# Carried sums and node merge in one stage with eight row buffers, and a second mixing with three pairs at work

## What was changed

`carry_tops` and `merge0` become one stage. Eight buffers of gathered rows replace two. The gathers from `sums` and those from `carries` have semaphores of their own, and the first eight pairs' gathers from `sums` are asked for right behind the four gathers of the carried sums; only those from `carries` wait for the store. The arithmetic of a pair and its order on VectorE stay.

In `mix1_keys`, `qk` and `v` have three buffers instead of two; `pkv` and `pcs` in PSUM, and the statistics, two instead of one. Tiles are turned straight from `g.u`, without a copy by ScalarE. The loop is written out for all 13 pairs. The scaling of pair n now stands in step n+1, its q in step n+2, the key-value product in step n+2, and its adding in step n+3.

```diff
-def carry_tops(nc, g, o):
+def merge0(nc, g, a):
+    HI, TB = 32, 8
+    o = g.o0
+        tb = r.sbuf("tb", [P, TB, 2, 2, SUM0])
...
+                def sums(n):
+                    done(pool, "merged", n - TB)
+                    for t in range(2):
+                        pool.indirect_dma_start(out=tb[:, n % TB, 0, t, :], out_offset=None, in_=o.sums[:, :],
...
+                def overs(n):
+                    for t in range(2):
+                        pool.indirect_dma_start(out=tb[:, n % TB, 1, t, :], out_offset=None, in_=o.carries[:, :],
...
+                for n in range(TB):
+                    sums(n)
+                pool.wait_ge(stored, 16)
+                for n in range(PAIRS):
+                    overs(n)
+                    if 2 <= n < PAIRS - TB + 2:
+                        sums(n + TB - 2)
...
-            carry_tops(nc, g, g.o0)
             merge0(nc, g, a)
```

```diff
-        un = r.sbuf("un", [P, 2, D])
-        qk = r.sbuf("qk", [P, 2, 2, 2, D])
-        v = r.sbuf("v", [P, 2, 2, D])
+        qk = r.sbuf("qk", [P, 3, 2, 2, D])
+        v = r.sbuf("v", [P, 3, 2, D])
-        pkv = r.psum("pkv", [P, KD, D])
-        pcs = r.psum("pcs", [P, KD])
+        pkv = [r.psum(f"pkv{s}", [P, KD, D]) for s in range(2)]
+        pcs = [r.psum(f"pcs{s}", [P, KD]) for s in range(2)]
...
+            @block.tensor
...
+                for n in range(PAIRS + 2):
+                    if within(n + 1):
+                        turn(n + 1)
+                    if within(n):
+                        project(n)
+                    if within(n - 2):
...
+                for n in range(PAIRS + 1):
+                    if within(n + 1):
+                        take(n + 1)
+                    if within(n - 1):
+                        norm(n - 1)
+                    if within(n):
+                        square(n)
...
-                pair_steps(dve, step, 0, 2)
...
+                for n in range(PAIRS + 3):
+                    if within(n - 2):
+                        keep(n - 2)
+                    if within(n - 1):
+                        scale(n - 1)
+                    if within(n):
+                        centre(n)
+                    if within(n - 3):
+                        add(n - 3)
```

More of the change, by code:

```diff
@@ L1823, in _, with done @@
                 ring_steps(dve, step, EP, ATTR - 1, WEIGH, LOOP0, RING0)
-def carry_tops(nc, g, o):
-    HI = 32
-    with Room(nc, "ct") as r:
+def merge0(nc, g, a):
+    HI, TB = 32, 8
+    o = g.o0
+    with Room(nc, "m0") as r:
+        tb = r.sbuf("tb", [P, TB, 2, 2, SUM0])
+        top = r.sbuf("top", [P, 2, 2, H0])
+        gap = r.sbuf("gap", [P, 2, 2, 2, H0])
+        fall = r.sbuf("fall", [P, 2, 2, 2, H0])
+        rden = r.sbuf("rden", [P, 2, 2, H0])
+        res = r.sbuf("res", [P, 2, 2, D])
+        bias = r.sbuf("bias", [P, D])
+        loaded = r.sem("loaded")
+        ld_sum, ld_over = r.sems("ld_sum", TB), r.sems("ld_over", TB)
+        m = {n: r.sem(n) for n in ("gaps_ready", "fell", "merged", "xdone")}
+        step_h, step_m, step_x = (r.sem(n) for n in ("step_h", "step_m", "step_x"))
+        def done(eng, name, n):
+            if n >= 0:
+                eng.wait_ge(m[name], n + 1)
         rows_ = r.sbuf("rows", [ORDERED, CUT, SUM0])
@@ L1851, in _ @@
                                             in_offset=bass.IndirectOffsetOnAxis(ap=o.tail[0:ORDERED, c:c + 1], axis=0)).then_inc(got, 16)
+                def sums(n):
+                    done(pool, "merged", n - TB)
+                    for t in range(2):
+                        pool.indirect_dma_start(out=tb[:, n % TB, 0, t, :], out_offset=None, in_=o.sums[:, :],
+                                                in_offset=bass.IndirectOffsetOnAxis(ap=o.end_row[:, 2 * n + t:2 * n + t + 1], axis=0)).then_inc(ld_sum[n % TB], 16)
+                def overs(n):
+                    for t in range(2):
+                        pool.indirect_dma_start(out=tb[:, n % TB, 1, t, :], out_offset=None, in_=o.carries[:, :],
+                                                in_offset=bass.IndirectOffsetOnAxis(ap=o.carry_row[:, 2 * n + t:2 * n + t + 1], axis=0)).then_inc(ld_over[n % TB], 16)
+                for n in range(TB):
[5 more added lines that the diff above has]
+                        sums(n + TB - 2)
             @block.sync
@@ L1856, in _ @@
                     sp.dma_start(ends[:, j, :], v.rearrange("(a n) -> a n", a=1).to_broadcast([HI + H0, ET])).then_inc(told, 16)
+                sp.dma_start(bias[:, :], to_all(a["gbias"], D)).then_inc(loaded, 16)
                 sp.wait_ge(kept, CUT)
@@ L1886, in _ @@
                     act.activation(out[:, c, 0:A0], pc[c][:, 0:A0], ACT.Copy).then_inc(kept, 1)
+                for n in range(PAIRS):
+                    done(act, "gaps_ready", n)
+                    done(act, "merged", n - 2)
+                    act.activation(fall[:, n % 2, :, :, :], gap[:, n % 2, :, :, :], ACT.Exp).then_inc(m["fell"], 1)
             @block.vector
@@ L1916, in _ @@
                 ins.then_inc(faded, 1)
[L1919 to L1941, removed]
-                for n in range(PAIRS):
[L1943 to L1995, removed]
@@ new lines, in head @@
+                def head(n):
+                    dve.wait_ge(ld_sum[n % TB], (n // TB + 1) * 32)
+                    dve.wait_ge(ld_over[n % TB], (n // TB + 1) * 32)
+                    c, b = n % 2, n % TB
+                    dve.tensor_tensor(top[:, c, :, :], tb[:, b, 0, :, A0:SUM0], tb[:, b, 1, :, A0:SUM0], ALU.max).then_inc(step_h, 1)
+                    dve.wait_ge(step_h, n + 1)
+                    done(dve, "fell", n - 2)
+                    dve.tensor_tensor(gap[:, c, :, :, :], tb[:, b, :, :, A0:SUM0], over(top[:, c, :, :], 1, [P, 2, 2, H0]),
+                                      ALU.subtract).then_inc(m["gaps_ready"], 1)
@@ new lines, in merge @@
+                def merge(n):
+                    c, b = n % 2, n % TB
+                    done(dve, "fell", n)
+                    for k in range(2):
+                        v = tb[:, b, k, :, 0:A0].rearrange("p t (h d) -> p t h d", h=H0)
+                        ins = dve.tensor_tensor(v, v, over(fall[:, c, k, :, :], 3, [P, 2, H0, D0 + 1]), ALU.mult)
+                    ins.then_inc(step_m, 1)
+                    dve.wait_ge(step_m, 4 * n + 1)
+                    dve.tensor_tensor(tb[:, b, 0, :, 0:A0], tb[:, b, 0, :, 0:A0], tb[:, b, 1, :, 0:A0], ALU.add).then_inc(step_m, 1)
+                    dve.wait_ge(step_m, 4 * n + 2)
+                    v = tb[:, b, 0, :, 0:A0].rearrange("p t (h d) -> p t h d", h=H0)
+                    dve.tensor_scalar(rden[:, c, :, :], v[:, :, :, D0], 1e-10, None, ALU.max).then_inc(step_m, 1)
+                    dve.wait_ge(step_m, 4 * n + 3)
+                    dve.reciprocal(rden[:, c, :, :], rden[:, c, :, :]).then_inc(step_m, 1)
+                    dve.wait_ge(step_m, 4 * n + 4)
+                    done(dve, "xdone", n - 2)
+                    dve.tensor_tensor(res[:, c, :, :].rearrange("p t (h d) -> p t h d", h=H0), v[:, :, :, 0:D0],
+                                      over(rden[:, c, :, :], 3, [P, 2, H0, D0]), ALU.mult).then_inc(m["merged"], 1)
+                    done(dve, "merged", n)
+                    dve.tensor_tensor(res[:, c, :, :], res[:, c, :, :], over(bias[:, :], 1, [P, 2, D]), ALU.add).then_inc(step_x, 1)
+                    dve.wait_ge(step_x, n + 1)
+                    dve.tensor_tensor(g.x[:, 2 * n:2 * n + 2, :], g.x[:, 2 * n:2 * n + 2, :], res[:, c, :, :], ALU.add).then_inc(m["xdone"], 1)
@@ L1998, in turn_pair @@
+                dve.wait_ge(loaded, 16)
+                head(0)
+                for n in range(PAIRS):
+                    if n + 1 < PAIRS:
+                        head(n + 1)
+                    merge(n)
 def turn_pair(pe, g, pt, un):
@@ L2912, in mix1_keys @@
         bias = r.sbuf("bias", [P, 3 * D])
-        un = r.sbuf("un", [P, 2, D])
         xt = r.sbuf("xt", [P, 2, KD, PW])
-        qk = r.sbuf("qk", [P, 2, 2, 2, D])
-        v = r.sbuf("v", [P, 2, 2, D])
+        qk = r.sbuf("qk", [P, 3, 2, 2, D])
+        v = r.sbuf("v", [P, 3, 2, D])
         k2 = r.sbuf("k2", [P, 2, 2, D])
         junk = r.sbuf("junk", [P, 2, D])
-        st = r.sbuf("st", [P, 4, 2, 2])
+        st = r.sbuf("st", [P, 2, 4, 2, 2])
         qn = r.sbuf("qn", [P, 2, 2, 2])
@@ L2924, in mix1_keys, with done @@
         pv = r.psum("pv", [P, 2, D])
-        pkv = r.psum("pkv", [P, KD, D])
-        pcs = r.psum("pcs", [P, KD])
+        pkv = [r.psum(f"pkv{s}", [P, KD, D]) for s in range(2)]
+        pcs = [r.psum(f"pcs{s}", [P, KD]) for s in range(2)]
         loaded, zeroed, last, rooted, asked = (r.sem(n) for n in ("loaded", "zeroed", "last", "rooted", "asked"))
-        m = Marks(nc, r, ("copied", "turned", "xt_ready", "projected", "v_ready", "centred", "squared", "k_ready", "k2_ready", "multiplied",
-                          "q_squared", "q_rooted", "kept", "q_kept", "kv_added"))
-        chain = r.sems("step", 16)
```

(181 more changed lines are left out.)

## What the kernel has to compute

```python
# first graph network: softmax over the edges of one destination
amax = segment_max(alpha, dst); ex = exp(alpha - amax[dst])
denom = segment_sum(ex, dst)
out = segment_sum(h_src * (ex / maximum(denom[dst], 1e-10))[..., None], dst)
return out.reshape(n, H * D) + bias
...
# second mixing: x is (1, 3125, 256)
q, k, v = split(x @ W_qkv + b_qkv, 3)
q = q - mean(q); k = k - mean(k)                     # over the features
q2 = q * q; k2 = k * k
k2 = l2_normalize(k2 / (sum(k2) + 1e-7), over nodes)
q2 = l2_normalize(q2 / (sum(q2) + 1e-7), over features)
kv = einsum('bnc,bnd->bcd', k2, v)
t2 = einsum('bnc,bcd->bnd', q2, kv) / sqrt(N)
return (v + t2) @ W_out + b_out
```

## Baseline

| | |
|---|---|
| median of three runs | 6554.75 us (6537.32 to 6557.75) |
| the profiled execution | 6537.67 us, span 6535.9 us |
| PE busy | 4792.2 us (73%) |
| VectorE (DVE) busy | 4619.3 us (71%) |
| ScalarE (ACT) busy | 3457.7 us (53%) |
| GpSimd (POOL) busy | 3245.4 us (50%) |
| granted TensorE clock, mean | 0.903 of full speed |

### One profiled run, no edit

How to read it: one execution, slowest core, us unless ns; L and a number is a source line. 1 busy time by engine, 2 the same in 40 slices (tenths; PEclk the granted TensorE clock), 3 DMA queues, 4 the chain that set the end, 5 groups by cost and what they waited for, 6 DMA issues and landing times. The chain is left out here.

```text
span 6535.9 us, 99912 instructions
## 1 busy us (share of the span) xinstructions
PE 4792.2 (73%) x19239; PEld 3544.4 (54%) x19239; DVE 4619.3 (71%) x7803; ACT 3457.7 (53%) x11445; POOL 3245.4 (50%) x3615
## 2 busy tenths in 40 slices
PE   0126546999922997788888779999778999976747
PEld 0114444556612885566666556666546666654536
DVE  5842796676744433599999569999659999954444
ACT  0012562333311332388888449999728999943223
POOL 0137775555521110477777557777647777740000
PEclk9997776898966998899999889999989999998779
DMA  2112214888821100499999559999748999940000
GB/s 81 52 42 73 61 30 135 250 250 239 262 83 51 49 2 15 159 278 280 280 281 285 146 181 273 274 275 274 213 117 262 275 275 274 274 107 8 3 16 20
DMA packets 772648, 1062.53 MB, mean 163 GB/s; under 512 B 162417, under 2 KB 617446, under 8 KB 772222
## 3 DMA queue, kind: packets, MB, share of 16 engines
q1 hardware_dynamic: 590050, 615.65, 29.3%
q0 software_dynamic: 129056, 389.87, 22.8%
q10 hardware_dynamic: 53312, 54.60, 2.4%
HBM read 720.59 MB, written 337.54 MB: 162 GB/s over the span
## 5 line engine op out<-in xcount | busy, mean ns | idle before, releaser
L2372 POOL DMA_INDIRECT at_kv<-kvrows,at_pick x1176 | 1141.0, 970 | 658.1 <-issue 322.4
L2441 ACT ACTIVATE at_kv<-at_kv,at_att 128x64 f32<-128x64 f32 x4704 | 1238.0, 336 | 7.4 <-DVE at_att L2523 7.4
L2422 PE MATMUL at_pm<-at_wv,at_same 128*128 128x256 f32 x4704 | 1211.4, 380 | 0.0
L2420 PE MATMUL at_pm<-at_kv,at_same 128*128 128x320 f32 x2352 | 876.5, 454 | 246.8 <-ACT at_new L2461 225.8
L2488 DVE TENSOR_TENSOR at_qk<-at_pq,at_kv 128x1536 f32<-128x1536 f32 x588 | 1030.2, 1752 | 26.9 <-PE at_pq L2409 26.3
L2494 DVE TENSOR_REDUCE at_own<-at_qk 128x24 f32<-128x1536 f32 x588 | 1032.3, 1756 | 10.3
L2422 PEld LDWEIGHTS at_pm<-at_wv,at_same 128*128 128x128 f32 x4704 | 897.2, 191 | 249.5 <-issue 3.0
L2441 ACT ACTIVATE at_wv<-at_kv,at_att 128x64 f32<-128x64 f32 x3528 | 955.5, 335 | 0.0
L2409 PE MATMUL at_pq<-at_qw,at_here 128*128 128x256 f32 x2352 | 628.0, 391 | 138.4 <-DMA at_qw<-places 111.3
L2420 PEld LDWEIGHTS at_pm<-at_kv,at_same 128*128 128x128 f32 x2352 | 401.5, 190 | 493.2 <-issue 258.5
L2384 POOL TENSOR_TENSOR at_wv<-at_kv,at_att 128x512 f32<-128x512 f32 x588 | 620.0, 1054 | 0.0
(11 more groups left out here) (661 smaller groups left out, 8043.7 us busy)
## 6 DMA issues: line engine op xcount, KB each, us to landing
o_sums<-at_new SPq DMA_DIRECT2D x588, 320.0 KB
at_qw<-places SPq DMA_DIRECT2D x1176, 128.0 KB
o_sums<-ga_new ACTq DMA_DIRECT2D x196, 272.0 KB
g_ut<-places SPq DMA_DIRECT2D x392, 132.0 KB
at_here<-masks SPq DMA_DIRECT2D x196, 256.0 KB, 4.0
ga_spread<-o_ranks SPq DMA_DIRECT2D x98, 256.0 KB
at_spread<-o_ranks SPq DMA_DIRECT2D x98, 256.0 KB, 4.9
masks<-at_here SPq DMA_DIRECT2D x98, 256.0 KB, 5.1
```

The source lines that it names most:

```text
L2372: pool.indirect_dma_start(out=kv[:, c, t, 0:KV], out_offset=None, in_=g.kvrows[:, :], in_offset=bass.IndirectOffsetOnAxis(ap=pick[:, c // ...
L2420: pe.matmul(p[:, 0:SUM1], picks, kv[:, c, t, 2 * G1 * DG:KV + D], start=True, stop=False)
L2422: mm = pe.matmul(p[:, DG:SUM1], picks, wv[:, c % 4, t, h, :], start=False, stop=(h == G1 - 2))
L2441: ins = act.activation(made, kv[:, c, t, (G1 + h) * DG:(G1 + h + 1) * DG], ACT.Copy, scale=att[:, c // 2 % 2, k, h:h + 1])
```

## Measured

Change in run time: -2.7%.

The changed kernel takes 6368.02 us (median of four runs, 6367.11 to 6377.1) against 6548.51 us before (median of four, 6537.32 to 6557.75). The ratio is 0.9728, with a 95% interval of 0.9708 to 0.9748.

What follows compares the result with a forecast made beforehand. The prediction took VectorE to bound the node merge and the PE the second mixing; savings of 72 + 74, about 146 us, taken from 6554.75, gave 6409 us, 8 times in 10 between 6380 and 6455.

Steps and rivals of the forecast that it cites:

- The merge: Node merge: eight buffers and early gathers let VectorE bound it, from about 1878 to near 1948 us; about 72 us saved.
- The mixing: Second mixing: the PE should bound it, 9.5 us a pair instead of 15.71; 12 x 6.2 = 74 us saved.
- the chain from projecting to scaling and the one PSUM sum: Second mixing before: these two (the sum is kv) were said to hold a pair for 15.71 us.
- three pairs at work: Second mixing after: with three pairs in progress the PE should bound it; 9.5 us a pair taken.
- a PE without long idle: Second mixing: such a PE should stay mostly at the upper clock level; the same matmul shows 379 and 796 ns.
- slow case: PE at lower clock all through the mixing, merge keeping 11.5 us a pair: about 6575 us; slower given 0.01.

## Afterwards

### Why the prediction was wrong

The direction was right, but the time fell below the range of 6380 to 6455 us: 6409 was forecast and 6368.02 measured.

- **The main cause of the outcome** is that one buffer was missing at each of two places. In the mixing, the key-value product of a pair had one PSUM sum, and the PE waited some 5 us a pair until VectorE had added the last one out of it. With nothing but a second such sum in the old kernel, the mixing fell from 226.2 to 134.2 us, 92.0 of the 100.5 us that the whole change took from it, and the kernel to 6460.84 us; with nothing but that sum taken back out of the new kernel, the mixing rose from 125.8 to 214.4 us. In the node merge it is the third buffer of gathered rows: in the joined stage of carried sums and merge, three buffers and no sums asked for early give 118.4 us, two buffers 175.5, against 178.9 for the two stages before and 108.1 with eight buffers.
- **The merge: about 72 us forecast, 70.8 measured.** The forecast was that merging starts at about 1878 us and ends near 1948, with VectorE as the limit at about 5.4 us a pair; its own end points (2022 before, 1948 after) give 74, not 72. Merging started at 1877.1 and ended at 1948.2. The limit was named rightly in the main: these 71.1 us are 13 pairs at 4.97 us of VectorE's work and three waits for gathered carries, 6.5 us together. The work was taken some 6 us too large and the waits were not named, so that these two nearly cancel. The end time agrees in part by luck: the stage began 2.9 us earlier in the new profile than in the old (1840.16, not 1843.03). Eight buffers were credited with the gain; three carry 60.5 us of it.
- **The mixing: 74 us forecast, 100.5 measured. This step failed, in its size.** The forecast read the PE's work as 7.9 us a pair at full clock, rightly, and then took 9.5 us a pair, which leaves 1.6 for gaps and stretches at the lower level. There were next to none: a pair took 8.03 us, with the PE busy 94.43 of 96.3 us at a granted clock of 1.00. That is 12 x 1.47 = 17.6 us. Another 8 us were not in the sum at all: the lead-in to the first pair shrank from 18.9 to 14.6 us and the run-out from 18.8 to 14.9. With the second PSUM sum alone in the old kernel the run-out fell to 15.0, while the lead-in stayed at 18.6, so the shorter lead-in comes from the other edits.
- **Which part does it.** The forecast named two things that hold a pair, the chain from projecting to scaling and the one PSUM sum, but credited three pairs at work. In the old order of steps two pairs do nearly as well, 8.39 us a pair, once the PSUM sum is doubled. Three are needed, by the order of the steps, only because the change also moved the product one step later: with two in the new order a pair takes 10.11 us, and centring waits for the product.
- **The clock follows the wait.** The forecast that a PE without long idle stays at the upper level held: 1.00 instead of 0.76. Before, the PE dropped to the lower level after an idle stretch of some 5 us in each pair. With that stretch filled by work that nobody needs, the clock was 1.00 and a pair still took 14.78 us. The filling was then itself the limit, 1.68 us too long, but the adding still ended 5.19 us behind the start of the filling; without the excess a pair would have taken about 13.2 us, an estimate. So the clock is an effect that magnifies the wait, not the cause. The Trainium skill, in "TensorE: Matmul & The Clock Gate", section "A second HAM failure mode: psum-queue depth-cycling", describes a kernel whose PE idles briefly between groups of matmuls while it cycles through PSUM banks, so that its clock swings between the levels. The old kernel's 0.76 and its matmuls at 379 to 796 ns agree with such a swing; its idle stretches were some 5 us, and came from a single PSUM sum.
- **The rest.** The mixing's shortfall of 26 us is most of the 41 us between forecast and measurement; with 100.5 in its place the sum would have been 6382 us. Most of the rest is the spread of the kernel before: the forecast subtracted from a median of 6554.75 us what it read in an execution of 6537.67, 17 us below. With one more run the median of before came to 6548.51. The forecast's slow case (the lower clock level all through the mixing, and a merge that stays at 11.5 us a pair) adds up to about 6571 us, not the 6575 that it gave; neither half of it occurred.

### What to carry to other kernels

Count, for each buffer between two engines, how many steps lie between its writing and its release in program order. Here a single PSUM sum was released late in VectorE's step, behind the centring of the next pair, and cost the PE some 5 us a pair; whether taking the adding ahead of the centring would have done as much with one sum was not run. Two row buffers hold only one pair in flight if the next pair is taken up before the last is merged: a pair then took 11.1 us on the mean, with three buffers 6.1. When a change takes away the wait that keeps the PE idle, price its work at the upper clock level and at its own duration: here idle time and lower clock went together (clock 0.76 with the wait, 1.00 without). Count a stage's lead-in and run-out apart from its steps.

### What the runs showed of the hardware

- A float32 matmul of 128x512 stands in the trace as two matmuls of 592 ns, about 0.43 us apart at the upper level: eight of them held the PE for 6.87 us.
- Four matmuls of 128x256 in the trace took 2.04 us behind an idle stretch of 4.07 us (the new kernel with one PSUM sum), and 1.03 us where the PE had been kept busy: the two clock levels.
- Stages that are the same in all kernels moved from run to run: the carried sums began at 1840.2 to 1859.4 us. The two changed stages repeated within about 1 us (mixing 125.3, 125.8 and 126.1 us; merge of before 178.9, 178.9 and 178.6), so a stage's own length tells apart what the whole kernel's time cannot.
